# Cross-attention of a gated block: TensorE work grouped by form, residual stores moved behind it, two-bank reads, results in place, and ScalarE's queue for the maxima

### Which function is being tuned?

```python
x = x + jnp.tanh(g_xattn[0]) * _L0_xattn_ref(_layernorm(x), ctx, ctx, mask, Wq, bq, Wk, bk, Wv, bv, Wo, bo)
x = x + jnp.tanh(g_ffn[0])   * _L0_ffn_ref(_layernorm(x), Wr, br, W_up, b_up, W_down, b_down)   # expert choice
x = x + jnp.tanh(g_xattn[1]) * _L1_xattn_ref(_layernorm(x), ctx, w_sim, b_sim, W_qv, b_qv)
x = x + jnp.tanh(g_ffn[1])   * _L1_ffn_ref(_layernorm(x), wg, W, b)                              # first choice

# the first attention, for one batch of 128 tokens (one tile)
q, k, v = heads(xn @ Wq + bq) / 4, heads(c @ Wk + bk), heads(c @ Wv + bv)      # 16 heads of 16
scores = where(mask == 0, -1e20, q @ k.T)                                      # 128 x 128 for each head
out = softmax(scores) @ v;  out = concat_heads(out) @ Wo + bo
```

### What was edited?

- TensorE's list for one tile is put in another order: `shifted`, `scores`, `max_T` together (all bf16, about half the rows), both halves of `context` together, then `shifted` and `scores`, then `output`, `turn_rows`, `turn_context` (all f32, 128x128 weights). Before, the same pieces alternated.
- Each exponential and each maximum reads two PSUM banks at once, 128x1024 instead of 2 times 128x512. The exponentials' buffers now alternate by tile.
- The two DMAs of a tile's maxima are issued from ScalarE's queue instead of SyncE's.
- The scores of tiles 0 to 3 and the first maxima are spread over the last three steps of the projections.
- The stores to `resid` leave the loop; eight stores of 512 KB are issued from SyncE during the search, behind the first expert's weights.
- The first-choice layer writes its results over the rows that it loaded; the ring of four `y` buffers and its waits go.

```diff
-        probs = [sb(f"probs{i}", [P, 4, P]) for i in range(4)]
+        probs = [sb(f"probs{i}", [P, HEADS // 2, P]) for i in range(4)]
...
-        ps = [ctx.enter_context(nc.psum_tensor(f"pb{i}", [P, 512], F32)) for i in range(8)]
+        ps_both = [ctx.enter_context(nc.psum_tensor(f"pb_two{i}", [P, 1024], F32)) for i in range(2)]
+        ps = [pair[:, i * 512:(i + 1) * 512] for pair in ps_both for i in range(2)]
+        ps += [ctx.enter_context(nc.psum_tensor(f"pb{i}", [P, 512], F32)) for i in range(4, 8)]
         ps_s, ps_st, ps_ctx, ps_ctxT = ps[0:2], ps[2:4], ps[4], ps[5]
         ps_aT, ps_nmT = ps[6][:, 0:D], ps[6][0:2 * HEADS, D:D + P // 2].bitcast(BF16)
+        ps_nmT_head = ps[1][0:2 * HEADS, P:P + P // 2].bitcast(BF16)
         ps_o = ps[7][:, 0:WIDE]
+        nmT_bank = lambda t: ps_nmT_head if t < 2 else ps_nmT
...
-            move_max(0)
-            store_parts(QUADS - 1)
-            move_max(1)
+            store_queries(QUADS - 1)
+            store_keys(QUADS - 1)
             for s in range(0, END):
-                if is_tile(s + 2):
-                    move_max(s + 2)
                 if s == 0:
                     for i in range(2):
                         sp.wait_ge(q_out[i], 32 * QUADS // 2)
@@ -307,15 +305,16 @@
                         sp.dma_start(qs[2][r:r + 1, :, :], qs[0][r:r + 1, :, :]).then_inc(ones_in, 16)
                         sp.dma_start(ks[2][r + 1:r + 3, :, :], ks[0][r + 1:r + 3, :, :]).then_inc(ones_in, 16)
                 q = s // QUAD + 2
+                if is_tile(s + 2):
+                    sp.wait_ge(nmT_s, s + 3)
                 if q < QUADS:
                     if s % QUAD in (0, 2):
                         load_queries(q, s % QUAD // 2)
-                    if s % QUAD in (1, 3):
-                        load_keys(q, s % QUAD // 2)
+                    if s % QUAD in (1, 2):
+                        load_keys(q, s % QUAD - 1)
                 t = s - 3
                 if is_tile(t) and t % 2:
                     sp.wait_ge(x1_s, t + 1)
-                    sp.dma_start(x1_t[:, t - 1:t + 1, :], x1[:, t - 1:t + 1, 0:D]).then_inc(x1_out, 16)
                     sp.dma_start(rows_t[:, t - 1:t + 1, 0:D], x1[:, t - 1:t + 1, 0:D]).then_inc(x1_out, 16)
...
-                for b in range(2):
-                    h = b * PAIRS + 4 * u
-                    V.tensor_reduce(neg_max[:, h:h + 4], ps_s[b][:].rearrange("p (h k) -> p h k", h=4),
-                                    AX.X, ALU.max, negate=True).then_inc(max_s, 1)
+                V.tensor_reduce(neg_max[:].rearrange("p (b u j) -> p u b j", b=2, u=2)[:, u],
+                                ps_both[0][:].rearrange("p (b j k) -> p b j k", b=2, j=4), AX.X, ALU.max, negate=True).then_inc(max_s, 1)
...
+                if q >= QUADS - 3:
+                    row_max(q - (QUADS - 3), 0)
                 if q + 2 < QUADS:
                     norm(q + 2)
                 if q:
                     values(q, 1)
+                if q >= QUADS - 3:
+                    row_max(q - (QUADS - 3), 1)
             q = QUADS - 1
+            low_parts(q, 0, 0)
+            low_parts(q, 0, 1)
             x_logits(q)
-            row_max(0, 0)
+            row_max(2, 0)
             low_parts(q, 1, 0)
-            row_max(0, 1)
+            row_max(2, 1)
             low_parts(q, 1, 1)
-            row_max(1, 0)
-            low_parts(q, 0, 0)
-            row_max(1, 1)
-            low_parts(q, 0, 1)
-            row_max(2, 0)
             values(q, 0)
-            row_max(2, 1)
+            row_max(AHEAD, 0)
             values(q, 1)
+            row_max(AHEAD, 1)
             dve.wait_ge(tanh_s, 1)
-            for s in range(0, END):
+            for s in range(1, END + 1):
+                if is_tile(s + AHEAD):
+                    row_max(s + AHEAD, 0)
+                if is_tile(s - 4):
+                    moments1(s - 4)
+                if is_tile(s - 2):
+                    normalise(s - 2)
+                if is_tile(s + AHEAD):
+                    row_max(s + AHEAD, 1)
                 if is_tile(s - 3):
                     residual(s - 3)
...
+            def move_max(t):
+                act.wait_ge(nmT_s, t + 1)
+                for half in range(2):
+                    r = half * HALF + ROWS
+                    act.dma_start(qs[t // QUAD % 3][r:r + 2, :, of_tile(t)],
+                                  nmT[t % 2][half * HEADS:(half + 1) * HEADS, :]).then_inc(nm_in[t % 2], 16)
 
             def exponentials(t, u):
                 act.wait_ge(st_ps, 2 * t + u + 1)
-                if t >= 1:
-                    act.wait_ge(av_ps, 2 * (t - 1) + u + 1)
-                for b in range(2):
-                    A.activation(probs[2 * u + b][:], ps_st[b][:].rearrange("p (h q) -> p h q", h=4), ACT.Exp,
-                                 bias=key_cols[:, 1, t:t + 1], scale=key_cols[:, 0, t:t + 1]).then_inc(exp_s, 1)
+                if t >= 2:
+                    act.wait_ge(av_ps, 2 * (t - 2) + u + 1)
+                A.activation(probs[t % 2 * 2 + u][:], ps_both[1][:].rearrange("p (h q) -> p h q", h=HEADS // 2), ACT.Exp,
+                             bias=key_cols[:, 1, t:t + 1], scale=key_cols[:, 0, t:t + 1]).then_inc(exp_s, 1)
...
+            exponentials(0, 0)
+            exponentials(0, 1)
+            max_out(2)
+            move_max(2)
+            def rows_out(t):
+                act.wait_ge(aT_ps, t + 1)
+                if t >= 1:
+                    act.wait_ge(o_ps, t)
+                A.activation(attnT[:], ps_aT.rearrange("p (h t) -> p h t", h=HALVES), ACT.Copy).then_inc(aT_s, 1)
+
+            def context_out(t):
+                act.wait_ge(av_ps, 2 * t + 2)
+                if t >= 1:
+                    act.wait_ge(ctxT_ps, t)
+                A.activation(ctxT[:], ps_ctx[:], ACT.Copy).then_inc(ctxT_s, 1)
+
+            for s in range(1, END):
                 if is_tile(s):
                     exponentials(s, 0)
-                t = s - 1
-                if is_tile(t):
-                    act.wait_ge(av_ps, 2 * t + 2)
-                    if t >= 1:
-                        act.wait_ge(ctxT_ps, t)
-                    A.activation(ctxT[:], ps_ctx[:], ACT.Copy).then_inc(ctxT_s, 1)
                 if is_tile(s + 2):
                     max_out(s + 2)
+                if is_tile(s - 1):
+                    context_out(s - 1)
+                if is_tile(s + 2):
+                    move_max(s + 2)
                 if is_tile(s):
                     exponentials(s, 1)
+                if is_tile(s - 2):
+                    rows_out(s - 2)
...
+            def output(t):
+                pe.wait_ge(aT_s, t + 1)
+                if t >= 1:
+                    pe.wait_ge(x1_s, t)
+                for h in range(HALVES):
+                    ins = M.matmul(ps_o, attnT[:, h, :], wo[:, h, :], start=(h == 0), stop=(h == HALVES - 1))
+                ins.then_inc(o_ps, 1)
+
+            def turn_rows(t):
+                pe.wait_ge(attn_s, t + 1)
+                pe.wait_ge(nmT_s, min(t + 5, TILES))
+                for h in range(HALVES):
+                    ins = M.transpose(ps_aT[:, h * P:(h + 1) * P], attn[t % 2][:, h * P:(h + 1) * P], ident[:])
+                ins.then_inc(aT_ps, 1)
+
+            def turn_context(t):
+                pe.wait_ge(ctxT_s, t + 1)
+                if t >= 1:
+                    pe.wait_ge(attn_s, t)
+                for g in range(4):
+                    ins = M.transpose(ps_ctxT[:, g * P:(g + 1) * P], ctxT[:, g * P:(g + 1) * P], ident[:])
+                ins.then_inc(ctxT_ps, 1)
+
+            for s in range(1, END):
                 if is_tile(s):
                     shifted(s, 0)
-                if is_tile(s - 1):
-                    context(s - 1, 1)
-                t = s - 3
-                if is_tile(t):
-                    pe.wait_ge(aT_s, t + 1)
-                    if t >= 1:
-                        pe.wait_ge(x1_s, t)
-                    for h in range(HALVES):
-                        ins = M.matmul(ps_o, attnT[:, h, :], wo[:, h, :], start=(h == 0), stop=(h == HALVES - 1))
-                    ins.then_inc(o_ps, 1)
+                if s == 1:
+                    pe.wait_ge(v_s, 2 * QUADS)
+                    context(0, 0)
+                    context(0, 1)
                 if is_tile(s + AHEAD):
                     scores(s + AHEAD, 0)
+                if is_tile(s + 2):
+                    max_T(s + 2)
+                if is_tile(s - 1) and s > 1:
+                    context(s - 1, 0)
+                    context(s - 1, 1)
                 if is_tile(s):
                     shifted(s, 1)
-                if is_tile(s + 2):
-                    max_T(s + 2)
-                if is_tile(s):
-                    if s == 0:
-                        pe.wait_ge(v_s, 2 * QUADS)
-                    context(s, 0)
-                t = s - 1
-                if is_tile(t):
-                    pe.wait_ge(ctxT_s, t + 1)
```

(175 more changed lines are left out.)

16 lines of the change are left out of this document (6 added, 10 removed).

### Where does the old version spend its time?

How to read it: one execution, slowest core, us unless ns; L and a number is a source line. 1 busy time by engine, 2 the same in 40 slices (tenths; PEclk the granted TensorE clock), 3 DMA queues, 4 the chain that set the end, 5 groups by cost and what they waited for, 6 DMA issues and landing times.

```text
span 737.1 us, 14924 instructions
## 1 busy us (share of the span) xinstructions
PE 665.6 (90%) x5371; PEld 471.4 (64%) x5371; DVE 422.7 (57%) x1310; ACT 319.6 (43%) x688; POOL 262.1 (36%) x380
## 2 busy tenths in 40 slices
PE   7899988999999978789999999998899999983882
PEld 5465645666666665577656566667788888873771
DVE  6655646888888768862122222214668876773552
ACT  1333324888888844352222212212655555411640
POOL 4101102344444430044454553321112332334664
PEclk9999998999999999999999999999999999996996
DMA  8659823777775149722535973227233541124921
GB/s 257 206 160 233 196 69 83 119 151 147 153 149 118 61 129 154 221 60 47 133 88 102 333 197 73 24 23 229 70 115 129 180 166 58 60 99 137 303 76 61
DMA packets 100848, 98.93 MB, mean 134 GB/s; under 512 B 22006, under 2 KB 91129, under 8 KB 100772
## 3 DMA queue, kind: packets, MB, share of 16 engines
q1 hardware_dynamic: 91560, 81.52, 42.3%
q0 software_dynamic: 9216, 16.46, 9.9%
HBM read 60.15 MB, written 38.05 MB: 133 GB/s over the span
## 4 chain that ended last, share of the span: by engine, by line
PE 45%; DVE 7%; issue 3%; ACT 3%; DMA 1%; POOL 1%; another core or an unknown queue 1%; POOLq 0%; SPq 0%; DVEq 0%; ACTq 0%
PE pc L1623 10%; PE pc L1600 8%; PE pc L2491 4%; PE pc L2188 3%; PE pc L2181 2%; PE pc L982 2%; PE pc L1576 2%; PE pc L1619 1%; PE pc L2179 1%; PE pc L2506 1%; PE pc L2226 1%; PE pc L2232 1%; PE pc L2248 1%; PE pc L1588 1%
## 5 line engine op out<-in xcount | busy, mean ns | idle before, releaser
L652 ACT ACTIVATE probs<-pb,b_key_cols 128x512 f32<-128x512 f32 x128 | 91.7, 765 | 6.9 <-PE pb L815 6.7
L1442 POOL DMA_INDIRECT scratch_resid<-y,k_idx x32 | 54.6, 1708 | 82.0 <-DVE y L1508 81.7
L487 DVE TENSOR_REDUCE neg_max<-pb 128x4 f32<-128x512 f32 x128 | 81.3, 677 | 4.4 <-PE pb L795 3.7
L1623 PE MATMUL pc<-w_dn,mid 128*128 128x256 f32 x320 | 73.3, 384 | 0.0
L1551 ACT ACTIVATE mid<-pc,b_up 128x512 f32<-128x512 f32 x35 | 24.0, 687 | 109.7 <-PE pc L1600 106.6
L1623 PEld LDWEIGHTS pc<-w_dn,mid 128*128 128x128 f32 x320 | 59.5, 190 | 12.7 <-issue 5.3
L1600 PE MATMUL pc<-gT,w_up 128*128 128x512 f32 x140 | 61.2, 592 | 0.0
L1508 DVE TENSOR_SCALAR y<-pc,gate 128x256 f32<-128x256 f32 x32 | 15.5, 484 | 65.4 <-PE pc L1623 47.6
L1433 POOL DMA_INDIRECT rows<-scratch_rows,k_idx x32 | 32.0, 999 | 51.4 <-DVE k_idx L1284 38.6
L1600 PEld LDWEIGHTS pc<-gT,w_up 128*128 128x128 f32 x140 | 26.6, 190 | 30.5 <-issue 30.1
L828 PE MATMUL pb<-probs,v_wide 128*32 128x128 f32 x1024 | 42.6, 283 | 0.3
(11 more groups left out here) (367 smaller groups left out, 1451.0 us busy)
## 6 DMA issues: line engine op xcount, KB each, us to landing
qs<-scratch_qparts SPq DMA_DIRECT2D x48, 128.0 KB, 4.2
ks<-scratch_kparts SPq DMA_DIRECT2D x48, 128.0 KB
w_dn<-in_W_down SPq DMA_DIRECT2D x8, 640.0 KB
scratch_slots<-s_zero SPq DMA_DIRECT2D x1, 4160.0 KB, 19.5
cT<-in_ctxT SPq DMA_DIRECT2D x8, 512.0 KB, 6.2
s_x<-in_x SPq DMA_DIRECT2D x8, 512.0 KB, 7.1
scratch_resid<-s_x SPq DMA_DIRECT2D x16, 256.0 KB, 4.2
scratch_rows<-s_x SPq DMA_DIRECT2D x16, 256.0 KB, 4.8
```

The source lines that it names most:

```text
L487: V.tensor_reduce(neg_max[:, h:h + 4], ps_s[b][:].rearrange("p (h k) -> p h k", h=4), AX.X, ALU.max, negate=True).then_inc(max_s, 1)
L652: A.activation(probs[2 * u + b][:], ps_st[b][:].rearrange("p (h q) -> p h q", h=4), ACT.Exp, bias=key_cols[:, 1, t:t + 1], scale=key_cols[ ...
L1442: pool.indirect_dma_start(out=T["resid"], out_offset=bass.IndirectOffsetOnAxis(ap=S["idx"][:, e, c:c + 1], axis=0), in_=y[e % 2][:, c, :], ...
L1623: ins = nc.tensor.matmul(here(c), mid[e % 2][m][:, c * P:(c + 1) * P], w_dn[e % 2][:, m, :], start=False, stop=(m == MT - 2))
```

### How long did it take before?

| | before |
|---|---|
| median of 3 runs | 736.46 us |
| the profiled execution, and its span | 738.85 us, 737.1 us |
| PE busy over the span | 665.6 us, 90% |
| ACT exponential, 128x512 | 764 ns mean, 4 a tile |
| ACT copies of the sums 128x512, of the rows 128x256, of the maxima 32x128 | 594, 384, 267 ns mean, one each a tile |
| DVE maximum of 128x512 | 676 ns mean, 4 a tile |
| PE product with the values (`context`), and its weight load | 284 and 111 ns mean |
| DMA, whole span | 98.93 MB, mean 134 GB/s |

### Faster or slower?

The kernel needs nearly the same time, 0.43% more.

The changed kernel takes 737.85 us (median of 42 runs, 732.32 to 743.19) against 734.49 us (42 runs, 731.20 to 738.88) before: a ratio of 1.0043, 95% interval 1.0029 to 1.0057. It is slower by 0.43%, about 3 us.

What follows compares the result with a forecast made beforehand. The prediction took TensorE to bound the attention, with ScalarE the next limit. It counted 8 us saved by the order and 3 us by moved scores, less 1 us for stores: -10 us, so 727 us, range 718 to 740.

Steps and rivals of the forecast that it cites:

- That TensorE bounds the loop: Attention loop: TensorE, busy 39.61 of 40 us, sets the time; only what shortens its own list counts.
- The saving by the new order: TensorE's list: four changes of form a tile instead of eight save about 0.25 us a tile, 8 us over 32.
- change of form: TensorE switching between unlike products: about 0.1 us behind bf16 work; the others together 0.05 to 0.1 us a tile.
- That ScalarE needs 4.2 us a tile, just what TensorE needs: Attention tile: 3.87 us busy, less perhaps 0.3, plus about 0.65 of issues left exposed behind the copy.
- the wide reads: ScalarE's exponentials in the attention loop: wider ones save perhaps 0.3 us a tile.
- The strongest way to the other side: ScalarE's queue can't run issues beside its copy: 4.85 us a tile, time near 744 us; slower had 0.15.
- The scores moved forward: Last projection steps: moved scores fill TensorE's 3.5 us idle between 100 and 120 us; 3 us counted.
- The stores in the search: Search: the moved stores cost perhaps 1 us where they meet the first gathers.
- The results in place: First-choice layer: writing results over the loaded rows was counted as nothing.
- the predicted sum of -10 us: Whole kernel: 8 us from the order and 3 us from moved scores, less perhaps 1 us for stores.

### Why was the prediction wrong?

The prediction was 727 us and faster; the kernel became 0.43% slower, 737.85 us. The main cause is shown: the two DMAs of each tile's maxima, issued from ScalarE's queue between the copy of the sums and the second exponential. With only these issues put back on SyncE the changed kernel took 724.55 us, a ratio to the kernel before of 0.9876 instead of 1.0043, which is 1.67% or 12.3 us less; with them left on ScalarE and put one place later, behind the exponential, it took 726.82 us, a ratio of 0.9914. In both, a tile of the steady loop took 4.02 us instead of 4.55.

The issues explain why nothing was gained in the steady loop, not yet the 3 us lost. In the two traces, the changed kernel starts the loop 6.2 us earlier, loses 5.4 us of that in the four tiles up to 141 us, and is 0.4 us late at the experts' first gather (317.56 against 317.14). It loses 1.4 us more there and makes up 1.8 us behind it, so the two end alike. The 3 us by which the medians differ can't be assigned from these traces.

**That TensorE bounds the loop: right before, wrong after.** Before, it was busy 39.61 of 40 us. After, it is busy 35.51 of 40 us and waits about 0.45 us a tile for the exponentials, so its own savings bring nothing while it waits.

**The saving by the new order: right, and put too low.** The prediction gave 0.25 us a tile. Undisturbed, a tile takes 4.02 us instead of 4.54, so 0.52 us. The distances between starts tell where. These pieces of the kernel before stood in front of `scores` (181.84), `shifted` (182.54) and `scores` (184.53):

```profile
181.13 0.66 PE L911 MATMUL pb<-s_ident,ctxT 128*128 128x128 f32 x4
181.84 0.40 PE L795 MATMUL pb<-ks,qs 49*128 49x128 bf16 x8
182.16 0.44 PE L920 MATMUL pb<-s_ident,attn 128*128 128x128 f32 x2
...
183.44 1.16 PE L893 MATMUL pb<-wo,attnT 128*128 128x264 f32 x4
```

From `output` to the piece behind it took 1.09 us before and 0.99 undisturbed after, `turn_rows` 0.38 and 0.22: these two have lost the change of form behind them and are 0.10 and 0.16 us shorter. `turn_context` went from 0.71 to 0.53 although a change follows it in both lists; what differs is the piece ahead of it, `context` before and `turn_rows` now. So these three saved 0.44 us a tile. By the two lists five changes stood behind f32 work before and two do now; the prediction put 0.05 to 0.1 us for such a change, and the three that went are worth about 0.15 each. The four groups of scores saved 0.06 to 0.08 us, not 0.2: by the two lists three changes stood behind bf16 work before, not four as the prediction counted, and two do now. The two halves of `context` saved 0.01 to 0.02. The Trainium skill, "TensorEngine Tiling (Array Packing)", section Key Properties, says that a change of the tiling mode drains TensorE. The traces agree in so far as pieces that lost a change of form became shorter by 0.10 and 0.16 us; joining the halves of `context` showed almost nothing.

**That ScalarE needs 4.2 us a tile, just what TensorE needs: this is the step that failed.** It had two faults. First, the part of the two issues that the copy in front of them doesn't hide was put at 0.65 us, 1.26 less a copy of 0.59, and was 0.86. Not all of the copy hides them: the maxima's own copy has to end first, the issues began 0.09 us after the copy of the sums and ran 1.28, and 0.10 us passed before the exponential. Second, ScalarE's need was taken as busy time plus that part, with no wait for TensorE. But `shifted` can't be written before the exponential has read the banks, and the exponential can't start before its products: TensorE and ScalarE hand the same two banks back and forth. Followed through one tile, from the end of one second exponential to the end of the next: 0.14 us to `shifted`, 0.44 to the first exponential, 1.10 to the copy of the maxima, 0.20 to the copy of the sums, 0.09 to the issues, 1.28 for them, 0.10 to the second exponential and 1.21 for it, 4.56 us together. In ScalarE's account that is 3.40 us busy (0.47 less than before, where 0.3 was assumed for the wide reads), 0.86 behind the issues and 0.31 waiting for `shifted`: 4.57, against 4.55 measured. This is the measured tile taken apart, not a second forecast of it; that the issues are what holds it is shown by the two runs without them in that place.

**The strongest way to the other side: right in kind.** It said that the issues can't run beside the copy and gave 4.85 us a tile (its terms add up to 4.83) and 744 us. They run beside it in part, so the tile came out at its old 4.55 us. With slower at 0.15 it got too little weight. In the traces the issues ran beside a copy, and with the issues one place later beside an exponential; an exponential behind them did not start until they ended, 0.86 us idle. The Trainium skill, "Advanced Engine Details and Errata", section Sequencer Loop, has the sequencer push engine instructions into the engine's queue and start control instructions itself. The traces agree, if an issue counts as one of these. The same section of the Trainium skill says that other engine instructions can be read and queued meanwhile. No trace shows the queue, only that the exponential did not start, and that decides here.

**The scores moved forward: right at the start, given back.** The prediction counted 3 us for them. The second tile reached `shifted` 6.2 us earlier (116.51 instead of 122.70). The last tile did so only 0.3 us earlier (258.77 and 259.08): the tiles early in the loop took up to 5.5 us, and one 8.64 with a stop of 2.71 us. The prediction had no term for that. All four other kernels with the moved scores stopped there as well, by 1.6 us (issues on SyncE) to 4.3 us (issues on ScalarE, one place later), waiting for the transfer of the maxima; what delays it was not tried.

**The stores in the search: 1 us counted, 1.4 to 3.1 measured.** The prediction counted 1 us where the moved stores meet the experts' first gathers. From the first gather to the first turned rows took 4.11 us before, 5.56 after, 4.11 with the stores put back alone. In the two faster kernels that keep the stores behind the loop it took 6.95 us (issues on SyncE) and 7.24 us (issues one place later); the first gather comes 13 to 15 us earlier there. Over the whole kernel it is not told from noise: with the stores put back the ratio was 1.0018 (0.9993 to 1.0044) against 1.0043 (1.0029 to 1.0057).

**The results in place** were counted as nothing and not tried by themselves; what they are worth stays open. There is a hint of a gain: from the first turned rows of the last layer's second expert to the end took 54.9 us before (682.2 to 737.1) and 53.0 to 54.0 us in the five traces with the change.

Without the issues in front of the exponential, the kernel is 9 us faster by the ratio of 0.9876, near the predicted sum of -10 us. That is luck in part: the steady tile saved twice what was counted, 0.52 us instead of 0.25, and late maxima, the early stop and the delayed gathers took much of it back.

### What carries over to other kernels?

A DMA issue can hold back the engine whose queue it is in, although no busy share shows it: before moving one, look how long it takes (here 0.62 us for 4 KB on ScalarE), and place it behind an instruction that runs at least as long, and ahead of one that no other engine is waiting for. When the bounding engine is made shorter, the next bound need not be the largest sum of busy times; here it was the ring in which two engines hand one buffer back and forth; add up that ring, waits and issues included. A transfer moved out of a full stage can meet something in the next: look at what starts there. And when work is moved forward, look at the first steps of the loop behind it, not only at the steady ones.

### What did the runs show of the hardware?

An issue on ScalarE's queue took 0.62 us, as on SyncE's (0.60 to 0.65), for a transfer of 4 KB. It ran beside the instruction ahead of it in the list, and, with the issues one place later, even where that one started 0.09 us after it (187.01 and 187.10), and the one behind the issues did not start before they ended. The Trainium skill, "DMA: Bandwidth & Descriptors", section Issuing engines are not separate DMA queues, calls the sequencer's time to start a DMA usually small beside the DMA itself. No trace here gives the time of the 4 KB transfer, so the two can't be compared; but 12.3 us of this kernel hung on that time.

With the issues put on ScalarE in the kernel before, right behind the copy of the maxima, the time was 801.73 us where 742 to 753 were expected. The waits of 1.5 us a tile gave 6.08 us a tile, and they also let the granted clock fall to 0.52 in every second tile, for another 1.55 us: there, waits of the bounding engine were paid for twice. In the changed kernel, with waits of 0.45 us, the clock stayed at 1.00 between 160 and 240 us.

Two exponentials over 512 columns took 1.42 to 1.45 us, one over 1024 columns 1.20; two maxima 1.26 to 1.28 us and one 1.22. Reading two banks in one instruction worked on both engines and saved ScalarE 0.2 us and VectorE 0.05.
